# A mixture-of-experts decoder layer: each gather of token rows, from the fifth expert tile on, also waits for a count of finished hidden products

### What does this kernel compute?

```python
logits = silu(t @ rw1 + rb1) @ rw2 + rb2
vals, idx = jax.lax.top_k(logits, 2)
masked = full(-inf).at[rows, idx].set(vals)
w = jax.nn.softmax(masked, axis=1)
eh = silu(einsum('td,edh->teh', t, ew1) + eb1)      # 256 -> 512
eo = einsum('teh,ehd->ted', eh, ew2) + eb2          # 512 -> 256
y = t + einsum('te,ted->td', w, eo)
```

### What does the change do?

A gather of tile t, for t of 4 and more, waits until `h_full` has reached t - 3. PE counts `h_full` up once for each tile, at the last product with the expert's first matrix; a count of t - 3 is reached with that of tile t-4. The two waits that were there stay.

```diff
                 if t >= SLOTS:
                     pool.wait_ge(tp_free, t - SLOTS + 1)
                     pool.wait_ge(gated, t - SLOTS + 1)
+                if t > SLOTS:
+                    pool.wait_ge(h_full, t - SLOTS)
                 known = B if t >= FULL else OLD
                 pool.indirect_dma_start(got[s], None, rows[0:known * L],
```

### Where does the old version spend its time?

How to read it: one execution, slowest core, us unless ns; L and a number is a source line. 1 busy time by engine, 2 the same in 40 slices (tenths; PEclk the granted TensorE clock), 3 DMA queues, 4 the chain that set the end, 5 groups by cost and what they waited for, 6 DMA issues and landing times.

```text
span 498.5 us, 11817 instructions
## 1 busy us (share of the span) xinstructions
PE 466.6 (94%) x3812; PEld 335.2 (67%) x3812; DVE 354.0 (71%) x837; ACT 276.4 (55%) x715; POOL 168.1 (34%) x184
## 2 busy tenths in 40 slices
PE   6999999999999999999999999998998999999970
PEld 2456469856559965557995645787887777778740
DVE  5754666796867678686678688897777885555566
ACT  4273756435647526555652666562766576667740
POOL 1230133040214222112404020334356765666531
PEclk9899999999999999999999999999899999999995
DMA  8901000125130031620003513627114238222755
GB/s 331 368 5 44 0 2 0 48 83 196 63 123 0 0 126 42 210 98 29 1 9 118 158 53 130 243 73 299 40 53 131 76 117 269 59 87 84 222 164 212
DMA packets 20414, 54.41 MB, mean 109 GB/s; under 512 B 3366, under 2 KB 9775, under 8 KB 19601
## 3 DMA queue, kind: packets, MB, share of 16 engines
q1 hardware_dynamic: 16336, 43.32, 24.3%
q0 software_dynamic: 3744, 9.47, 6.5%
q10 hardware_dynamic: 288, 1.05, 0.6%
HBM read 36.98 MB, written 17.76 MB: 110 GB/s over the span
## 4 chain that ended last, share of the span: by engine, by line
PE 52%; issue 19%; DVE 15%; DMA 5%; POOL 5%; ACT 2%; DVEq 1%; ACTq 0%; POOLq 0%; SPq 0%
PE pj L1458 15%; PE op L1694 7%; PE pj L1673 5%; PE pj L1776 4%; DMA picked<-wch,dst_row 3%; PE op L1776 2%; PE sc L1650 2%; DMA cst<-rows,src_row 2%; POOL pn L456 2%; PE sc L1787 1%; POOL rstd L426 1%; PE sc L1545 1%; DVE stats L764 1%; PE tpB L1787 1%; PE tpA L1787 1%
## 5 line engine op out<-in xcount | busy, mean ns | idle before, releaser
L1458 PE MATMUL pj<-up,up_f 128*128 128x512 f16 x480 | 108.8, 381 | 3.5 <-DVE down L1302 1.1
L1458 PEld LDWEIGHTS pj<-up,up_f 128*128 128x128 f16 x480 | 46.0, 98 | 59.6 <-DVE rope L934 5.2
L676 ACT ACTIVATE p<-sc,nm 128x128 f32<-128x128 f32 x128 | 45.3, 368 | 39.3 <-DVE nm L1297 39.2
L456 POOL TENSOR_TENSOR pn<-p,inv 128x256 f32<-128x256 f32 x64 | 37.9, 613 | 80.6 <-DVE inv L1256 80.6
L474 POOL DMA_INDIRECT cst<-rows,src_row x39 | 42.4, 1086 | 35.4 <-DVE up_f L1224 22.3
L1776 PE MATMUL pj<-up_f,up 128*128 128x128 f16 x624 | 53.1, 223 | 0.1
L1776 PEld LDWEIGHTS pj<-up_f,up 128*128 x624 | 43.7, 99 | 10.8 <-issue 0.2
L487 POOL DMA_INDIRECT picked<-wch,dst_row x39 | 40.1, 1029 | 22.2 <-issue 9.3
L426 POOL TENSOR_TENSOR rstd<-veps,nhalf 128x4 f32<-128x4 f32 (+1 forms) x13 | 12.7, 974 | 103.4 <-DVE veps L772 103.1
L548 ACT ACTIVATE down<-pj,bias 128x512 f32<-128x512 f32 x48 | 32.5, 685 | 26.5 <-PE pj L1458 26.4
L727 ACT ACTIVATE up_f<-pj,halved 128x128 f32<-128x128 f32 x104 | 29.7, 368 | 28.2 <-PE pj L1776 28.2
(11 more groups left out here) (272 smaller groups left out, 1025.6 us busy)
## 6 DMA issues: line engine op xcount, KB each, us to landing
raws<-in_staged SPq DMA_DIRECT2D x12, 512.0 KB, 5.3
split<-halved SPq DMA_DIRECT2D x12, 512.0 KB, 4.0
down<-split SPq DMA_DIRECT2D x4, 1024.0 KB, 9.2
rows<-row SPq DMA_DIRECT2D x4, 528.0 KB
small<-in_x SPq DMA_DIRECT2D x4, 512.0 KB, 3.4
up<-in_ctx SPq DMA_DIRECT2D x4, 512.0 KB, 4.7
v<-in_w SPq DMA_DIRECT2D x2, 1024.0 KB, 9.1
resid<-outs SPq DMA_DIRECT2D x4, 512.0 KB
```

The lines of the kernel that those rows point to most:

```text
L456: pool.tensor_tensor(pn2[:, n % 2, k], p2[:, n % 2, k], inv2[:, n % 2, k].unsqueeze(2).to_broadcast([P, 2, P]), ALU.mult)\
L676: last = act.activation(p2[:, s, i, :], sc[s][:, i * P:(i + 1) * P], ACT.Exp, bias=nm2[:, s, i:i + 1], scale=1.0, accum_out=sum2[:, s, i:i ...
L1458: last = pe.matmul(out, w(c), v(c), start=(i == 0), stop=(i == len(terms) - 1))
```

### What were the times without the change?

| what | value |
|---|---|
| time, median of 3 runs | 499.69 us (498.78 to 500.1) |
| profiled execution, own time | 500.4 us |
| profiled execution, span | 498.5 us |
| PE busy | 466.6 us, 94% of the span |
| DVE busy | 354.0 us, 71% |
| ACT busy | 276.4 us, 55% |
| POOL busy | 168.1 us, 34% |
| gathers, line 474 | 39, mean 1086 ns of POOL each |
| scatters, line 487 | 39, mean 1029 ns of POOL each |
| granted PE clock, mean | 0.981 of full speed |

### What was predicted before the run?

The prediction took PE to set the pace of the expert loop, about 3.1 us a tile. It summed 499.7 + 0.6 at the tail + perhaps 0.1 for one late gather to about 500.4 us, range 498.8 to 502.2 us.

### Faster or slower?

About level: a run takes 0.42% more time than it did.

| what | before | changed |
|---|---|---|
| time, median of 17 runs | 499.84 us (498.55 to 500.73) | 501.9 us (500.68 to 503.28) |
| ratio to before | | 1.0042, 95% interval 1.0031 to 1.0054 |
| profiled execution, own time | 500.4 us | 503.16 us |
| profiled execution, span | 498.5 us | 501.3 us |

The kernel is slower by 0.42%, about 2.1 us.

What follows compares the result with a forecast made beforehand.

Steps and rivals of the forecast that it cites:

- within 0.3%: Whole kernel: the measured time stays within 0.3% of the time before, given a chance of 0.60.
- the new wait, on the finished products, comes last: Middle of the expert loop: products end at 440.96 us, rows are freed at 440.33 us; gathers start about 0.6 us later.
- most gathers have slack: Expert loop: transposes stand about 6.5 us behind their gather's start, median landing takes 3.5 us, so nearly 3 us are left.
- Perhaps 0.1 for one late gather in the loop: Expert loop: only gathers near the longest landing of 6.9 us pass the lag to PE, adding perhaps 0.1 us.
- 0.6 at the tail: End of the loop: a scatter landing in 7.4 us holds DVE 1.53 us; starting later, it adds 0.6 us.
- POOL has room: Expert loop: POOL's two issues, gather and scatter, together take some 2.7 us of the 3.1 us of a tile.
- The way to a clearly slower kernel: Several gathers and scatters under the large loads were on the limit: five waits of 0.6 us each, about 502.7 us.

### Why was the prediction right in direction and short in size?

The measured time, 501.9 us, lies 1.5 us above the predicted 500.4 us and within the range of 498.8 to 502.2 us. The range is wide against the effect: a loss of 0.7 us was forecast and one of 2.1 us measured, three times as much. The change made the kernel 0.42% slower, where "within 0.3%" had been thought likeliest.

The main cause: the added wait lets POOL (GpSimd) start each gather, and the scatter behind it, 0.7 to 1.1 us later, and this reaches PE (TensorE), which transposes each gathered tile, at the two places where other large transfers share the DMA engines, the 2 MB load of the residual (gather of tile 21) and the four 512 KB loads of finished rows (gather of tile 38). With the wait only on the 15 gathers around these places (tiles 19 to 24 and from 30 on) the kernel took 1.0043 times the time before (1.0028 to 1.0058), the same as the full change with 1.0042; with the wait on 18 other gathers and not there, 0.9996 (0.9983 to 1.0009). These runs show where the loss arises. That the other transfers are why is read from the traces, where these two gathers fly for 6.6 to 8.4 us instead of about 3; no run moved a load.

- That the new wait, on the finished products, comes last, and not the old one on the freed buffer: right. The lag was put at 0.63 us; it measured 0.73 us in the middle of the loop and 1.1 us at the gathers of tiles 21 and 38.
- That most gathers have slack: right. In the middle of the loop PE kept its 3.07 us from one tile to the next with every gather late.
- "Perhaps 0.1 for one late gather in the loop", the term of the sum for gathers that use up their slack: this term failed most. The prediction itself read that the gather of tile 21 had kept PE waiting for 0.44 us in the kernel before. A gather that is already waited for has no slack, so its whole lag goes through: PE came 1.31 us later to tile 21 in the profile, and still 0.94 us later to tile 23. With the wait on the gathers of tiles 19 to 24 alone the kernel took 1.0024 times the time before, 1.2 us.
- "0.6 at the tail", for one late scatter that DVE waits for: the place was right, the size too small by half. With the wait on the gathers from tile 34 alone the kernel took 1.0025 times the time before, 1.25 us. The prediction followed the late scatter to DVE and left out the gather: in the profile the last gather landed late (7.70 us in flight), and it was this landing that PE waited for. DVE waited 2.80 us instead of 1.13 for another scatter besides.
- That POOL has room, with 2.7 us of work in 3.1 us: wrong. A lagged scatter took 1.34 us instead of 1.00, so work and issue came to 2.98 us of the 3.08 us of a tile. In the kernel that left the wait off from tile 34 on, POOL stayed late to the end without any added wait, with scatters of 1.43 to 1.48 us. Elsewhere it came back: after the last gather with the wait (tile 18, 24 or 29) it was in its old place at the second to fourth gather that followed.
- The way to a clearly slower kernel that the prediction named, several transfers on the limit under the large loads for about 502.7 us, was the right mechanism: it named five waits of 0.6 us, and there were two places worth about 1.2 us each.

What stays open: at the end of the loop, the share of the late gather and that of the late scatters. In the changed kernel's profile DVE finished the activations that PE wanted next at 475.3 us (474.65 + 0.68), 0.35 us before the transposes could start, so both paths were nearly as late; in the other three profiles with lagged gathers there it was 0.81 to 0.89 us before. The gather landed last in all four. With the wait only on the gathers of tiles 19 to 24, DVE also waited 1.96 us for that scatter and PE reached tile 38 on time. So the profiles speak for the gather, but POOL issues both in one order, and no run moved one without the other. Open is also what share of the loss is a lower granted PE clock behind the long wait at tile 38 (last section): it cost 1.1 to 1.5 us in the three profiles that had it, and how often it comes in the executions that were only timed isn't known. Open too is why the same wait placed ahead of the scatters, where it moved nothing after the first two, still measured 1.0013 (1.0001 to 1.0025); in its one profile the last gather flew for over 8 us though it started no later than before.

### What carries over to other kernels?

The slack of a prefetch is not its median: look at the transfers that fly while a large load shares the DMA engines, and count any that an engine already waits for as having none. A wait that is met only a little after the old one moves a whole queue of work behind it, here the scatters too. Ask also whether an engine has time to catch up: POOL seemed to have 0.4 us of every 3.1 us free, but its scatters grew with the lag. It took two to four tiles to come back in the middle of the loop and had not come back after five at its end.

### What did the runs show of the hardware?

In the changed kernel the median gather landed 2.9 us after its start (3.5 in the kernel before); those of tiles 21 and 38, under the large loads, needed 6.6 to 8.4 us over the eight profiles where PE waited for them. By the Trainium skill ("DMA: Bandwidth & Descriptors", section on queues, rings and completion order) each DMA engine takes its queues in turn, a packet at a time, so a gather on one queue has to share with a large load on another. The changed kernel's trace agrees in that the DMA engines are full there (share 1.03 from 470 to 473 us) and flights more than double.

The scatter instruction itself takes POOL about 1.00 us, or up to 1.51 us. In the middle of the changed kernel's loop the slow ones begin while DVE runs its 0.69 us instruction on line 1226, as at 440.80 us; in the kernel before the scatter at this place began 0.58 us ahead of that instruction (439.29 against 439.87 us) and took 1.00 us. The Trainium skill ("GPSIMD Engine Reference", specifications) says that POOL shares its ways into the on-chip memory with DVE and meets contention with DVE instructions of two inputs from there, and line 1226 is one. The traces agree in that the overlap lengthens the scatter: over the eight profiles 88 scatters begin while that instruction runs, 0.07 to 0.54 us after its start, and each ends 0.85 to 0.91 us after that instruction ends, whatever its own start. One that begins 0.1 us earlier in it takes 0.1 us longer, as the 1.43 to 1.48 us in the kernel with the wait left off from tile 34 on. So POOL gains nothing by coming a little earlier, until it starts the scatter ahead of that instruction; 118 scatters that began ahead of it and were still running when it began took at most 1.02 us.

After the long wait at tile 38 the granted PE clock fell in some executions. The changed kernel, windows of 2 us (columns: time, busy time and count of PE, PEld, DVE, ACT, POOL, then granted clock, DMA share, GB/s), and then the kernel with the wait only from tile 34 on:

```profile
476.00:478.00 2.00, 2.00 (x17) 1.49 (x16) 1.33 (x3) 0.60 (x1) 0.97 (x1) 0.68 0.24 92
478.00:480.00 2.00, 2.00 (x15) 1.53 (x14) 0.24 (x1) 0.00 (x0) 0.97 (x1) 0.50 0.49 137
```

```profile
476.00:478.00 2.00, 2.00 (x26) 1.61 (x25) 1.20 (x3) 0.07 (x1) 0.00 (x0) 1.00 0.20 72
478.00:480.00 2.00, 2.00 (x25) 1.48 (x22) 0.97 (x2) 1.77 (x5) 0.97 (x1) 1.00 0.94 291
```

At 0.50, the lower level of 1.2 GHz, six products took 0.85 us instead of 0.50, and from the transposes of tile 38 to the last product of the loop PE took 11.37 to 11.51 us in the three profiles with the fall, 10.05 to 10.27 us in the other five. Ahead of this PE had waited 1.63 us in the first kernel; in the second it had waited longer, 2.16 us, and kept 1.00, so the wait alone does not decide it. To the end of the span the three took 25.42 to 25.62 us from there, the other five 24.06 to 25.17 us.
